# A graph-attention layer on eight cores: the attention moved behind the A22 products in TensorE's order

**Profile.** One profiled execution on the slowest core, in us unless ns is written; L12 is line 12 of the kernel. 1 busy time (PEld: TensorE's weight loads), 2 busy tenths in 40 slices (PEclk: granted clock), 3 DMA queues, 4 the chain that ended last, 5 costly groups with the idle time before them and its releaser, 6 DMA issues.

```text
span 132.1 us, 2324 instructions; the slowest of 8 cores (130.6 to 132.1 us)
## 1 busy us (share of the span) xinstructions
PE 124.4 (94%) x756; PEld 111.7 (85%) x756; DVE 105.4 (80%) x237; ACT 84.4 (64%) x212; POOL 78.7 (60%) x102
## 2 busy tenths in 40 slices
PE   6899999999999999999999999999999999999920
PEld 2277878788999988889899999999999999998910
DVE  0168599869999799799799695979937778699891
ACT  4122497878330697664784997577476899869750
POOL 0000000899999999997868996455132659912960
PEclk9999999999999999999999999999999999999995
DMA  3899998830000002816246413801276053053065
GB/s 53 190 269 223 364 208 322 210 150 0 2 0 5 0 2 69 330 22 234 101 163 197 122 40 118 204 0 40 105 169 171 2 197 121 0 182 141 0 252 225
DMA packets 7851, 17.18 MB, mean 130 GB/s; under 512 B 672, under 2 KB 1696, under 8 KB 7840
## 3 DMA queue, kind: packets, MB, share of 16 engines
q1 hardware_dynamic: 7696, 16.78, 42.6%
q10 hardware_dynamic: 144, 0.26, 0.5%
HBM read 12.85 MB, written 4.19 MB: 129 GB/s over the span
## 4 chain that ended last, share of the span: by engine, by line
PE 82%; DVE 8%; DMA 4%; issue 2%; ACT 2%; DVEq 0%; ACTq 0%
PE banks L457 65%; PE banks L797 7%; PE banks L706 7%; DMA wqk_raw<-in_wqk 4%; DVE wy_lo L1351 2%; PE banks L803 2%; DVE xo_lo L1351 1%; PE banks L718 1%; DVE p_lo L1496 1%; DVE last_stats L1849 1%; DVE m_lo L1351 1%; DVE x_in L1354 0%; ACT wy_hi L1166 0%; DVE x_in L1856 0%; PE banks L821 0%
## 5 line engine op out<-in xcount | busy, mean ns | idle before, releaser
L457 PE MATMUL banks<-xo_hi,m_hi 128*128 128x256 f32 (+1 forms) x88 | 27.5, 312 | 0.0
L457 PE MATMUL banks<-xo_lo,m_hi 128*128 128x256 f32 (+1 forms) x88 | 27.4, 312 | 0.0
L457 PE MATMUL banks<-xo_hi,m_lo 128*128 128x256 f32 (+1 forms) x88 | 27.4, 311 | 0.0
L457 PE MATMUL banks<-wy_hi,xo_hi 128*128 128x384 f32 (+1 forms) x80 | 26.3, 328 | 0.1
L457 PE MATMUL banks<-wy_hi,xo_lo 128*128 128x384 f32 (+1 forms) x80 | 26.1, 326 | 0.0
L457 PE MATMUL banks<-wy_lo,xo_hi 128*128 128x384 f32 (+1 forms) x80 | 26.0, 326 | 0.0
L457 PEld LDWEIGHTS banks<-xo_hi,m_hi 128*128 128x128 f32 x88 | 16.5, 188 | 1.2
L457 PEld LDWEIGHTS banks<-xo_hi,m_lo 128*128 128x128 f32 x88 | 16.5, 188 | 1.1
L457 PEld LDWEIGHTS banks<-xo_lo,m_hi 128*128 128x128 f32 x88 | 16.5, 188 | 1.1
L1863 POOL TENSOR_TENSOR wy_lo<-w_raw,wy_hi 128x512 fp32r<-128x512 f32 x2 | 2.5, 1298 | 22.6 <-ACT wy_hi L1107 22.6
L457 PEld LDWEIGHTS banks<-wy_hi,xo_hi 128*128 128x128 f32 x80 | 15.1, 188 | 1.1 <-issue 0.5
(11 more groups left out here) (181 smaller groups left out, 327.2 us busy)
## 6 DMA issues: line engine op xcount, KB each, us to landing
x_in<-in_x SPq DMA_DIRECT2D x8, 512.0 KB, 4.9
raw<-in_xt SPq DMA_DIRECT2D x6, 512.0 KB, 4.8
out_y<-x_in SPq DMA_DIRECT2D x6, 512.0 KB, 3.4
wqk_raw<-in_wqk SPq DMA_DIRECT2D x3, 512.0 KB, 8.5
w_raw<-in_w SPq DMA_DIRECT2D x2, 512.0 KB, 14.5
wqk_raw<-in_xt SPq DMA_DIRECT2D x2, 512.0 KB, 6.2
adj_in<-in_adjt SPq DMA_DIRECT2D x8, 128.0 KB, 5.5
out_y<-x_in SPq DMA_DIRECT2D x3, 256.0 KB, 2.1
```

The lines of the kernel that those rows point to most:

```text
L457: last = nc.tensor.matmul(to, lt[:, c, :], rt[:, c, :], start=opens and c == n == 0, stop=c == 1 and n == 2, skip_group_check=not opens)
```

**Starting point.**

| | before |
|---|---|
| median of 3 runs | 134.16 us (133.81 to 134.87) |
| the profiled execution: time | 133.84 us |
| its span, slowest core | 132.1 us (all cores 130.6 to 132.1) |
| PE busy | 124.4 us (94%), 756 matmuls |
| DVE busy | 105.4 us (80%) |
| ACT busy | 84.4 us (64%) |
| POOL busy | 78.7 us (60%) |
| chain that ended last | PE 82%, DVE 8%, DMA 4%, issue 2%, ACT 2% |

**Task.**

```python
output = x @ weight
q, k = x @ wq, x @ wk
alpha = q @ k.T
alpha = maximum(alpha, 0) * (adj != 0)
alpha = softmax(alpha, axis=1)          # over the nodes n of alpha[n, m]
y = layernorm(x + alpha @ output)
```

**Modification.** In each steady step the call of `attend` moves from ahead of the A22 product of V to behind the A22 product of Y. Its waits move with it; the matmuls, the other engines and their orders stay as they are. The tail (`last_pairs`) is not touched.

```diff
@@ half(r, k) of TensorE @@
                     pe.wait_ge(y_s1, my + 1)
                     y_product(A12, j, s_next, y_a)
-                if there(r, k - 1):
-                    attend(r, k - 1)
                 if has_v:
                     pe.wait_ge(v_u3, m + 1)
                     if not seven_here:
...
                 if has_y:
                     pe.wait_ge(y_u3, my + 1)
                     y_product(A22, j, s_next, y_b)
+                if there(r, k - 1):
+                    attend(r, k - 1)
                 if has_v:
                     pe.wait_ge(v_c22, m + 1)
                     if m == 0:
```

**Estimate beforehand.** The prediction took TensorE to set the time in the steady steps, so only its waits count. It added 0.65 us for the first step's wait to 134.16 us: 134.8 us, range 133.9 to 136.1.

**After the run.** Change in run time: +1.5%.

The changed kernel takes 136.08 us (median of 4 runs, 135.79 to 137.23) against 134.51 us for the kernel before in the same comparison: ratio 1.015, 95% interval 1.0103 to 1.0197. It is slower by 1.6 us between the medians, more than twice the 0.65 us that were forecast. The ratio is taken from fast runs alone and stands for 2.0 us (1.4 to 2.6), a little more than the medians show.

A forecast was written before the change was run, and what follows sets the result against it.

The forecast's parts named there:

- the 0.65 us that were forecast: First steady step: A22 of V waits for u3 until 66.4 us, not 65.73 for p_lo; about 0.65 us lost.
- step from 104.87 to 107.1: Fourth step: start in us of VectorE's residual, before and as forecast; everything behind it comes about 2 us later.
- The step that failed: Behind the fourth step's late residual: VectorE's idle time and distance to TensorE's readers absorb nearly all of about 2 us.
- the sum: Whole kernel: 134.16 us plus 0.65 us for the first step's wait gives 134.8 us; nothing added for the late residual.
- the strongest against it: Last pairs: late residual makes TensorE wait for wy_lo, or p_lo behind it, another 1.5 us: 136.3 us; no separate chance.
- The chance of 0.77: Whole kernel: result within 1% 0.77; faster by over 1% 0.05, slower by over 1% 0.18.

**Why the prediction was wrong: right on the first wait, wrong on what the late residual costs.**

The kernel became slower by 1.6 us between the medians (ratio 1.015, 1.0103 to 1.0197), and the main cause is two new waits of TensorE. With the attention put back ahead of A22 in the first and the fourth steady step alone, the change kept in the other two, the ratio to before was 0.999 (0.995 to 1.0031): no loss is seen anywhere else. The costlier of the two, 0.91 us of the 1.67, is the one that the prediction put at nearly nothing.

That TensorE bounds the steady steps, and that the change can only move waits: right. Before, its only wait there was some 0.4 us for p_lo in the first step; the gain on offer was no larger.

That A22 of V, put in the place of the attention, must wait for u3 (the VectorE addition that it builds on), since VectorE comes to it behind p_lo (the attention's operand), 0.65 us lost: right. The stretch over the first step grew by 0.76 us (median of eight cores), and with the attention put back in that step alone it was as before, 28.67 us. The 0.65 fits one kind of core only. Between p_lo and u3 stands an operation of VectorE, xo_lo, that took 0.41 us on three cores of the changed kernel and 0.94 to 0.96 on five; A22 started 0.72 to 0.73 us behind the end of p_lo on the three, 1.25 to 1.28 on the five. The prediction had priced it from a core with 0.41, and 0.76 is the median over both kinds.

That in the fourth step A22 can go at once: right, TensorE has no wait there.

That VectorE's residual starts about 2 us later in the fourth step: right in kind, it waits 1.67 us for the attention. Counted from where TensorE begins the attention and the two A22 products, in whichever order (103.86 us before, 105.21 after), it began 1.01 us behind before and 2.76 after, 1.75 us later, the time of the two A22 products. The prediction's step from 104.87 to 107.1 is 0.5 us more than the 1.75 that it named itself. The Trainium skill, "PSUM — Partial Sum Buffer", section "Engine vs sequencer instructions", has the rule: the queues of ScalarE, VectorE and GpSimd are strict FIFO. The trace agrees for VectorE: A22 of V had ended at 106.42 us, but its addition stood behind the waiting residual until 109.19, and y_diff ended at 111.16; with the residual moved behind these additions it ended at 107.99.

The step that failed is the next one: "I expect VectorE's idle time and the distance to the readers on TensorE to take up nearly all of that." In the third step that holds: the residual waits 1.73 us, and the stretch from the second to the fourth step is no longer than before (25.30 us against 25.33). Behind the fourth step it does not. There the stretch to the next attention grew from 11.98 to 12.89 us of equal work, 0.91 us, on every core within 0.02. The prediction looked at VectorE and at TensorE's reader of VectorE's wy_lo, which is held by only 0.10 us (its matmul starts 0.27 us behind the one ahead, at 112.69, where 0.17 is usual). It left out the engines behind VectorE. ScalarE squares the residual, and in its order the casts of wy_hi stand behind the squares; GpSimd makes the wy_lo that the A12 product of the last pairs reads from the last of these casts. The slack there could be read in the timeline before:

```profile
108.70 0.60 ACT L953 CAST wy_hi<-yt 128x512 fp32r<-128x512 f32 x1
...
111.25 1.34 POOL L1863 TENSOR_TENSOR wy_lo<-yt,wy_hi 128x256 fp32r<-128x256 f32 x1 [0.26 <-ACT wy_hi L958]
...
113.03 0.34 PE L457 MATMUL banks<-wy_hi,xo_hi 128*128 128x384 f32 x1
```

GpSimd's wy_lo ended at 112.59 us and the product began at 113.03, 0.44 us later. Measured again from where TensorE begins the attention and the A22 products, wy_lo ended 8.73 us behind before and 9.85 after (at 115.06), 1.12 us later; 1.12 less 0.44 is the gap of 0.68 us that stands between A12's matmul at 115.20 and the end of the issue of the one ahead, at 114.52 (its start at 114.40 and the usual 0.12). The 0.68 and the 0.10 are most of the 0.91; the rest stands right behind these two waits, where the first matmul is 0.25 us from the next instead of 0.17.

The lateness reaches ScalarE twice, through the squares and through y_diff (a VectorE subtraction behind the residual, which ScalarE's cast reads), and the runs show that each suffices. With VectorE's additions moved ahead of the residual the stretch behind the fourth step fell by only 0.22 us, ScalarE being held by its squares; with the squares left out it did not fall at all, ScalarE waiting 2.90 us for y_diff; with both edits it fell by 0.93 us, to the length before, and the ratio to 1.0059 (1.0019 to 1.0099).

So the sum missed a second term of 0.9 us, of which 0.2 came back at the end of the kernel. The prediction did name this way as the strongest against it, a wait for wy_lo in the last pairs, and priced it at 1.5 us without working it out; the wy_lo was GpSimd's and not the VectorE one that it had read. That the time lies inside the range, at its edge of 136.1 us, is that rival half come true and no merit of the sum. The chance of 0.77 for a result within 1% was too high.

The 0.2 us that came back belong to a small wait of TensorE at the attention of the seventh pair. In the timeline before it waits for p_lo:

```profile
119.86 0.60 DVE L1798 SCALAR_TENSOR_TENSOR p_lo<-expd,row_inv,p_hi 128x128 fp32r<-128x128 f32 x2
...
120.52 0.50 PE L718 MATMUL banks<-v_hi,p_hi 128*128 128x512 f32 x1
```

The matmul ahead had started at 120.23, and 0.17 us later it would have been the attention's turn. In the changed kernel TensorE comes to this place later, p_lo is done 0.4 us ahead (122.25 against 122.64), and the wait is gone. With the attention of the fourth step put back, the stretch behind the last pairs' attention takes 10.2 us again, as before, and not 10.0.

Open: what the measured time lost beyond the 1.4 us of the stretches, 0.2 us by the medians and up to 1.2 by the ratio's interval.

**What to carry to other kernels.**

Where an operation of the bounding engine is moved, follow its consumer through every in-order queue that it stands in, not only to that queue's own readers: here the chain went from VectorE over ScalarE and GpSimd back to TensorE, 8 us later. The price of a delay is the delay less the slack that it meets on the way, link by link: here 1.75 us at the residual were 1.14 at ScalarE's cast (L953), 1.12 at GpSimd's low part and 0.68 at TensorE. The last slack, 0.44 us, stood in the trace before. A steady step may have the slack where the tail has none, as the third step and the last pairs show here. When two paths join at one instruction and end within 0.1 us of each other, relieving one of them shows next to nothing, so take both away before calling a path innocent.

**What the runs showed of the hardware.**

The same VectorE operation, xo_lo from raw and xo_hi with 128x256 elements, took either 0.41 us or 0.94 to 0.96 us, nothing between, in the first step of sixteen cores (eight before, eight after). In the kernel after, on its slowest core, it stands at 65.74 us with 0.95 us, while GpSimd makes an xo_lo of its own from 65.63 to 66.41; in the kernel before, on its slowest core, it started at 65.61 with 0.41 us, GpSimd's having ended at 65.53. Over the 64 cores of all eight traces it is the same: on the 24 with the long one GpSimd's xo_lo was under way when it started, and it ended 0.27 to 0.29 us behind GpSimd's end; on the other 40 it took 0.41 or 0.42 us. On two of these 40 a GpSimd operation (raw from raw) started 0.01 us behind it; there GpSimd's took 1.00 us, where the same operation took 0.74 on the core shown.

The Trainium skill, "SBUF — State Buffer", section "Who interferes with whom", says that a VectorE instruction with two SBUF inputs contends with a GpSimd instruction that reads SBUF; these rows agree, the long one on that slowest core ending 0.28 us behind GpSimd's end. No run here took the overlap away on purpose. Since u3 stood right behind it, half a microsecond of VectorE's time was TensorE's too on those cores: A22 started 1.25 to 1.28 us behind the end of p_lo, and 0.72 to 0.73 where xo_lo was short.

The p_lo ahead of it differs too: 1.35 to 1.48 us in the first step of the sixteen cores, beside operations of GpSimd, and 0.61 or 0.62 in the fourth, where GpSimd was idle as it started. So the place at which the first step waits, for p_lo before and for u3 after, lies some 0.8 us later than p_lo alone would put it. That this is GpSimd's doing was not tested either.
